# Ternary weights and inverse roots: the work of ScalarE and GpSimd put on VectorE, in another order

## The diff under test

- The magnitude sums move from ScalarE (`Abs` with accumulation) to VectorE (max of w and -w with accumulation); ScalarE's queue still issues the loads.
- The ternary step moves from two `sign` on ScalarE and an add on GpSimd to two compares and a combination on VectorE; its loads move from GpSimd's queue to ScalarE's, where each tile's store stands between its own load and the next tile's.
- The ternary step no longer runs six tiles at a time in the x1 loop: all 96 tiles are emitted ahead of the attention row.
- The re-layout is emitted four items to each tile of the x1 loop from the first one on, and its first item waits for the stores of all 96 tiles.
- In the x1 loop and the quantizer loop 1/sqrt no longer goes through ScalarE: reciprocal, `Sqrt` and two Newton steps become a seed by integer arithmetic and three Newton steps on VectorE.

```diff
--- before.py
+++ after.py
@@ -155,6 +155,21 @@
     s2c = sb("s2c", [P, 16], F32)
     am2 = sb("am2", [P, 8], F32)
     svec = sb("svec", [P, 32], F32)
+
+    def emit_rsqrt(vcol, out, waits=()):
+        vi = vcol.bitcast(I32)
+        oi = out.bitcast(I32)
+        t2c = svec[:, 29:30]
+        b.op("vector", mk("tensor_scalar", oi, vi, -0.5, 1597463007.0, Alu.mult, Alu.add),
+             inc="vV", waits=list(waits))
+        ev = None
+        for _ in range(3):
+            b.op("vector", mk("scalar_tensor_tensor", t2c, out, 1.0, out,
+                              Alu.mult, Alu.mult), inc="vV")
+            b.op("vector", mk("tensor_mul", t2c, t2c, vcol), inc="vV")
+            b.op("vector", mk("tensor_scalar", t2c, t2c, -0.5, 1.5, Alu.mult, Alu.add), inc="vV")
+            ev = b.op("vector", mk("tensor_mul", out, out, t2c), inc="vV")
+        return ev
     wacc = sb("wacc", [P, 4], F32)
     tcols = sb("tcols", [P, 12], F32)
     rowt = sb("rowt", [1, 16], F32)
@@ -202,10 +217,9 @@
                               Alu.mult, Alu.subtract), inc="vV")
 
     p0_scrap = p0f[:, :]
-    sgA_s = [p0scr[:, 0:1024], p0scr[:, 2048:3072],
-             AR1[:, 0:1024], AR1[:, 2048:3072]]
-    sgB_s = [p0scr[:, 1024:2048], p0scr[:, 3072:4096],
-             AR1[:, 1024:2048], AR1[:, 3072:4096]]
+    sgA = p0scr[:, 0:1024]
+    sgB = p0scr[:, 1024:2048]
+    qout = [p0scr[:, 2048:3072], p0scr[:, 3072:4096]]
 
     def w3_tile(m, j):
         if m < 2:
@@ -230,7 +244,7 @@
             stg = wstg[:, slot * 1024:(slot + 1) * 1024]
             waits = []
             if idx >= 2:
-                waits.append(("sP0", p0b_abs[idx - 2]))
+                waits.append(("vV", p0b_abs[idx - 2]))
             src = w3_tile(m, j)
             ld = None
             for q4 in range(4):
@@ -241,11 +255,13 @@
             aw = [(f"qA{slot}", ld)]
             if idx >= 2:
                 aw.append(("gC", 2 * (idx - 2) + 2))
-            b.op("scalar", mk("activation", p0_scrap, stg[:, 0:512], Act.Abs,
+            b.op("vector", mk("scalar_tensor_tensor", p0_scrap, stg[:, 0:512], -1.0,
+                              stg[:, 0:512], Alu.mult, Alu.max,
                               accum_out=svec[:, 20 + slot:21 + slot]),
-                 inc="sP0", waits=aw)
-            ab = b.op("scalar", mk("activation", p0_scrap, stg[:, 512:1024], Act.Abs,
-                                   accum_out=svec[:, 22 + slot:23 + slot]), inc="sP0")
+                 inc="vV", waits=aw)
+            ab = b.op("vector", mk("scalar_tensor_tensor", p0_scrap, stg[:, 512:1024], -1.0,
+                                   stg[:, 512:1024], Alu.mult, Alu.max,
+                                   accum_out=svec[:, 22 + slot:23 + slot]), inc="vV")
             p0b_abs.append(ab)
             p0b_tiles_done[0] += 1
             n -= 1
@@ -257,7 +273,7 @@
             idx = p0b_emitted[0]
             m = idx // 32
             slot = idx % 2
-            aw0 = [("sP0", p0b_abs[idx])]
+            aw0 = [("vV", p0b_abs[idx])]
             if idx == 0:
                 aw0.append(("vV", e_init_v))
             b.op("gpsimd", mk("tensor_add", wacc[:, m:m + 1], wacc[:, m:m + 1],
@@ -293,49 +309,39 @@
         scale_ready[m] = ev3
 
     p0c_state = {"i": 0, "signB": {}, "comb": {}, "st": {0: [], 1: []}}
-    qas_bnd = {}
 
     def p0c_tiles(n):
         while p0c_state["i"] < 96 and n > 0:
             idx = p0c_state["i"]
             m, j = divmod(idx, 32)
             slot = idx % 2
-            s4 = idx % 4
             stg = wstg[:, slot * 1024:(slot + 1) * 1024]
-            lw = [("sP0", p0b_abs[95])]
+            lw = [("vV", p0b_abs[95])]
             if idx >= 2:
-                lw.append(("sP0", p0c_state["signB"][idx - 2]))
+                lw.append(("vV", p0c_state["signB"][idx - 2]))
             src = w3_tile(m, j)
             ld = None
             for q4 in range(4):
-                ld = b.dma("gpsimd", "qMB",
+                ld = b.dma("scalar", f"qA{slot}",
                            mk("dma_start", out=stg[:, q4 * 256:(q4 + 1) * 256],
                               in_=src[:, q4 * 256:(q4 + 1) * 256]),
                            waits=lw if q4 == 0 else ())
-            wA = [("qMB", ld), ("vV", scale_ready[m])]
-            if len(p0c_state["st"][slot]) >= 2:
-                wA.append((f"qAS{slot}", p0c_state["st"][slot][-2]))
-            sa = sgA_s[s4] if m < 2 else sgA_s[s4].bitcast(F16)
-            sb_ = sgB_s[s4] if m < 2 else sgB_s[s4].bitcast(F16)
-            b.op("scalar", mk("sign", sa, stg, bias=tcols[:, 6 + m:7 + m]),
-                 inc="sP0", waits=wA)
-            vB = b.op("scalar", mk("sign", sb_, stg, bias=tcols[:, 3 + m:4 + m]), inc="sP0")
+            wA = [(f"qA{slot}", ld), ("vV", scale_ready[m])]
+            qv = qout[slot] if m < 2 else qout[slot].bitcast(F16)
+            b.op("vector", mk("tensor_scalar", sgA[:, :], stg, tcols[:, 3 + m:4 + m], 2.0,
+                              Alu.is_gt, Alu.mult), inc="vV", waits=wA)
+            vB = b.op("vector", mk("tensor_scalar", sgB[:, :], stg, tcols[:, 6 + m:7 + m], 2.0,
+                                   Alu.is_ge, Alu.mult), inc="vV")
             p0c_state["signB"][idx] = vB
-            vC = b.op("gpsimd", mk("tensor_add", sa, sa, sb_), inc="gC",
-                      waits=[("sP0", vB)])
+            wC = []
+            if len(p0c_state["st"][slot]) >= 1:
+                wC.append((f"qAS{slot}", p0c_state["st"][slot][-1]))
+            vC = b.op("vector", mk("scalar_tensor_tensor", qv, sgA[:, :], -2.0, sgB[:, :],
+                                   Alu.add, Alu.add), inc="vV", waits=wC)
             p0c_state["comb"][idx] = vC
-            sw = [("gC", vC)]
-            if len(p0c_state["st"][slot]) >= 1:
-                sw.append((f"qAS{slot}", p0c_state["st"][slot][-1]))
-            st = b.dma("scalar", f"qAS{slot}", mk("dma_start", out=s3_tile(m, j), in_=sa),
-                       waits=sw)
+            st = b.dma("scalar", f"qAS{slot}", mk("dma_start", out=s3_tile(m, j), in_=qv),
+                       waits=[("vV", vC)])
             p0c_state["st"][slot].append(st)
...
             p0c_state["i"] += 1
             n -= 1
 
@@ -466,9 +472,14 @@
     e_qgn_all = [b.cnt["qGN0"], b.cnt["qGN1"]]
 
     p0_scale(0)
+    p0c_tiles(16)
     p0_scale(1)
+    p0c_tiles(28)
     p0_scale(2)
-
+    p0c_tiles(28)
+    p0c_tiles(24)
+
+    e_qas_all = [b.cnt["qAS0"], b.cnt["qAS1"]]
     e_grps = b.cnt["tM"]
     e_vmm = {}
     emv = None
@@ -570,12 +581,8 @@
             slot = rt_slots[sl]
             lw = []
             if i == 0:
-                lw += [("qAS0", qas_bnd[0][0]), ("qAS1", qas_bnd[0][1]),
+                lw += [("qAS0", e_qas_all[0]), ("qAS1", e_qas_all[1]),
                        ("tM", e_p2_tensor)]
-            elif i == 16:
-                lw += [("qAS0", qas_bnd[1][0]), ("qAS1", qas_bnd[1][1])]
-            elif i == 32:
-                lw += [("qAS0", qas_bnd[2][0]), ("qAS1", qas_bnd[2][1])]
             if i >= 2:
                 lw.append((f"qTS{sl}", rt_state["st"][i - 2]))
             if kind == "gu":
@@ -694,19 +701,7 @@
                           svec[:, 10:11], Alu.mult, Alu.mult), inc="vV")
         b.op("vector", mk("tensor_sub", svec[:, 12:13], svec[:, 11:12], svec[:, 12:13]), inc="vV")
         b.op("vector", mk("tensor_single_scalar", svec[:, 12:13], svec[:, 12:13], LN_EPS, Alu.add), inc="vV")
-        ev_r = b.op("vector", mk("reciprocal", svec[:, 13:14], svec[:, 12:13]), inc="vV")
-        es_s = b.op("scalar", mk("activation", svec[:, 14:15], svec[:, 13:14], Act.Sqrt),
-                    inc="sC", waits=[("vV", ev_r)])
-        first = True
-        for _ in range(2):
-            b.op("vector", mk("scalar_tensor_tensor", svec[:, 15:16], svec[:, 14:15], 1.0,
-                              svec[:, 14:15], Alu.mult, Alu.mult), inc="vV",
-                 waits=[("sC", es_s)] if first else ())
-            first = False
-            b.op("vector", mk("tensor_mul", svec[:, 15:16], svec[:, 15:16], svec[:, 12:13]), inc="vV")
-            b.op("vector", mk("tensor_scalar", svec[:, 15:16], svec[:, 15:16], -0.5, 1.5,
-                              Alu.mult, Alu.add), inc="vV")
-            b.op("vector", mk("tensor_mul", svec[:, 14:15], svec[:, 14:15], svec[:, 15:16]), inc="vV")
+        emit_rsqrt(svec[:, 12:13], svec[:, 14:15])
         ev_t2 = b.op("vector", mk("tensor_scalar", t2scr, hbuf, svec[:, 10:11], svec[:, 14:15],
                                   Alu.subtract, Alu.mult), inc="vV")
         t2b = AR4[:, 3072:4096]
@@ -719,11 +714,8 @@
         b.dma("gpsimd", "qGX1", mk("dma_start", out=s_x1[qt * 128:(qt + 1) * 128, :], in_=hbuf),
               waits=[("vV", ev_x1)])
         prev_ep[qt] = {"x_done": ev_x1}
-        p0c_tiles(6)
-        if qt >= 8:
-            rt_emit(4)
-
-    p0c_tiles(96)
+        rt_emit(4)
+
     rt_emit(64)
     e_rt_wgwu = [("qTS0", rt_state["st"][30]), ("qTS1", rt_state["st"][31])]
```

(4 more changed lines are left out.)

## The computation

```python
x = x + attn(layernorm(x))            # x: 4 x 4096 x 1024, f32
x = x + ffn(layernorm(x))

def attn(x):                          # softmax rows sum to 1, "v" enters by its column sums
    ...
    y = einsum('bqk,bvd->bqd', att, v)
    h = x + (einsum('bqd,ed->bqe', y, w_fc) + b_fc)
    return (h - mean(h)) * rsqrt(var(h) + 1e-5) * gamma + beta

def weight_quant(w):                  # ternary weights
    scale = 1 / clip(mean(abs(w)), 1e-5)
    return clip(round(w * scale), -1, 1) / scale

def act_quant(x):                     # 8-bit rows
    scale = 127 / clip(max(abs(x), axis=-1), 1e-5)
    return clip(round(x * scale), -128, 127) / scale

def ffn(x):                           # w_gate, w_up: 4096 x 1024; w_down: 1024 x 4096
    g = silu(act_quant(x) @ weight_quant(w_gate).T)
    u = act_quant(x) @ weight_quant(w_up).T
    return act_quant(g * u) @ weight_quant(w_down).T
```

## The kernel as it stood

| | us |
|---|---|
| median time (2 runs, 4420.48 to 4457.73) | 4439.11 |
| the profiled execution's own time | 4413.98 |
| its span on the slowest core (core 7; the others from 4365.4) | 4412.4 |
| busy: TensorE matmul | 851.6 (19%) |
| busy: VectorE | 1224.7 (28%) |
| busy: ScalarE | 637.3 (14%) |
| busy: GpSimd | 667.3 (15%) |
| chain that ended last: DMA 29%, VectorE 21%, TensorE 14%, issue 11%, ScalarE 8%, GpSimd 7% | |

### Its profile

One profiled execution on the slowest core, in us unless ns is written; L12 is line 12 of the kernel. 1 busy time (PEld: TensorE's weight loads), 2 busy tenths in 40 slices (PEclk: granted clock), 3 DMA queues, 4 the chain that ended last, 5 costly groups with the idle time before them and its releaser, 6 DMA issues.

```text
span 4412.4 us, 22386 instructions; the slowest of 8 cores (4365.4 to 4412.4 us)
## 1 busy us (share of the span) xinstructions
PE 851.6 (19%) x3852; PEld 428.4 (10%) x3852; DVE 1224.7 (28%) x2428; ACT 637.3 (14%) x954; POOL 667.3 (15%) x904
## 2 busy tenths in 40 slices
PE   1121120120000000000000000910901670375055
PEld 1121120000000000000000000300400230132022
DVE  1211122022112111101000277473373148025601
ACT  1122120001111111111110000310310031012100
POOL 1110101024444433333330000000000000000000
PEclk9999999955555555555555555955955895687588
DMA  3333334422222233334335311502402530362144
GB/s 86 97 102 100 102 100 140 98 60 70 85 72 78 77 93 100 99 94 97 93 93 130 93 43 53 157 19 70 149 19 77 162 96 29 95 172 67 39 106 151
DMA packets 450251, 404.26 MB, mean 92 GB/s; under 512 B 252481, under 2 KB 375361, under 8 KB 448066
## 3 DMA queue, kind: packets, MB, share of 16 engines
q1 hardware_dynamic: 236034, 163.66, 13.7%
q10 hardware_dynamic: 179712, 125.88, 11.1%
q0 software_dynamic: 34368, 113.29, 7.8%
HBM read 251.67 MB, written 96.47 MB: 79 GB/s over the span
## 4 chain that ended last, share of the span: by engine, by line
DMA 29%; DVE 21%; PE 14%; issue 11%; ACT 8%; POOL 7%; SPq 5%; ACTq 4%; DVEq 1%; POOLq 0%
DVE AR L35 14%; PE pb L35 14%; SPq L35 5%; DMA wstg<-w_gate 5%; DMA wstg<-w_down 5%; DMA wstg<-w_up 4%; ACTq L35 4%; DMA AR<-s_wd2t 4%; POOL wstg L35 3%; DVE svec L35 3%; ACT AR L35 3%; DMA AR<-s_wd 3%; POOL AR L35 3%; ACT p0scr L35 3%; ACT p0f L35 2%
## 5 line engine op out<-in xcount | busy, mean ns | idle before, releaser
L35 PE MATMUL pb<-AR 128*128 128x512 bf16 (+1 forms) x3072 | 699.4, 386 | 2762.0 <-DMA AR<-s_wg2t 2092.6
L35 PEld LDWEIGHTS pb<-AR 128*128 128x128 bf16 (+1 forms) x3072 | 303.2, 99 | 3158.6 <-issue 2842.8
L35 DVE TENSOR_TENSOR AR<-AR 128x1024 f16<-128x1024 f16 (+2 forms) x464 | 295.6, 637 | 456.2 <-ACT AR L35 344.8
L35 DVE SCALAR_TENSOR_TENSOR svec<-svec 128x1 f32<-128x1 f32 x96 | 33.8, 352 | 1120.2 <-ACT svec L35 1113.5
L35 POOL DMA_DIRECT2D s_xq<-AR x32 | 17.2, 537 | 1543.6 <-DVE svec L35 962.2
L35 POOL TENSOR_TENSOR AR<-AR 128x1024 f32<-128x1024 f32 (+2 forms) x80 | 169.0, 2112 | 490.0 <-ACT AR L35 291.0
L35 PE MATMUL pb<-ones_cf,xstage 128*128 128x1 f32 x512 | 110.3, 352 | 547.3 <-DVE xstage L35 547.3
L35 ACT ACTIVATE p0scr<-wstg,tcols 128x1024 bf16<-128x1024 f32 (+1 forms) x96 | 110.1, 1147 | 474.9 <-DMA wstg<-w_gate 158.6
L35 ACT ACTIVATE AR<-wstg,tcols 128x1024 bf16<-128x1024 f32 (+1 forms) x96 | 110.1, 1147 | 470.7 <-DMA wstg<-w_gate 160.3
L35 ACT ACTIVATE p0f<-wstg 128x512 f32<-128x512 f32 x192 | 120.8, 629 | 356.7 <-DMA wstg<-w_gate 120.5
L35 ACT ACTIVATE AR<-pb,a1g 128x512 f16<-128x512 f32 x128 | 87.9, 687 | 557.1 <-PE pb L35 550.5
(11 more groups left out here) (111 smaller groups left out, 1046.2 us busy)
## 6 DMA issues: line engine op xcount, KB each, us to landing
AR<-s_wg2t SPq DMA_DIRECT2D x256, 128.0 KB, 2.8
AR<-s_wu2t SPq DMA_DIRECT2D x256, 128.0 KB, 3.1
AR<-s_wd2t SPq DMA_DIRECT2D x128, 256.0 KB, 2.6
wstg<-w_gate ACTq DMA_DIRECT2D x128, 128.0 KB, 2.4
AR<-x_full POOLq DMA_DIRECT2D x64, 256.0 KB, 5.7
wstg<-w_up ACTq DMA_DIRECT2D x128, 128.0 KB, 2.3
wstg<-w_down ACTq DMA_DIRECT2D x128, 128.0 KB, 2.3
wstg<-w_gate POOLq DMA_DIRECT2D x128, 128.0 KB, 3.4
```

Source lines behind the costliest of these rows:

```text
L35: return getattr(E, meth)(*args, **kw)
```

## Forecast, written ahead of the run

It took the ternary step's serial load, ScalarE, GpSimd and store as the bound, no engine being full. Savings of 165 (sums) and 420 (1390 for 1809 us) less 12 (quantizer) made 573 us: 3870 us, range 3740 to 4010.

## Timing with the edit

The kernel now needs 12.7% less time.

| | before | after |
|---|---|---|
| median time, us | 4417.44 (10 runs, 4407.87 to 4457.73) | 3858.62 (11 runs, 3843.68 to 3877.01) |
| span of the profiled core, us | 4412.4 | 3859.0 |

The ratio is 0.8733, 95% interval 0.8707 to 0.8759: 559 us less.

A forecast was written before the change was run, and what follows sets the result against it.

The forecast's parts named there:

- The sums: First pass: with sums on VectorE two loads are under way, 5.4 us a tile for 7.1, 165 us less in 96 tiles.
- Split, attention row and gamma: Between 693 and 932 us: about 200 of these 239 us stay in series, w_v products fitting beneath the ternary step.
- The ternary step: Still no prefetch: load 4.25 us, two compares, combination, about 1 us store issue and gaps; 8.2 us a tile, 790 us.
- The x1 loop: Now alone: 18.9 us a tile, 4.7 us store wait and longer Newton chain make 24.4 us, or 390 us.
- The 10 us left over: Last, unexplained term in the sum of 1390 us for the stretch from last magnitude sum to quantizer's first combination.
- The quantizer loop: Keeps 18.2 us a tile and gains 0.8 us from the Newton chain, 12 us longer in all.
- the 14 us a ternary tile: Old ternary step: load, ScalarE, GpSimd and store in series fill 1350 us, with the x1 loop stretched to its pace.
- the whole old stretch of 1809 us: From last magnitude sum (693 us) to quantizer's first combination (2502 us); 1390 us were to replace it, 420 less.
- half a sentence without a price: X1 loop: the re-layout runs beside it and should end within it; no size given.
- The way to no gain: Ternary step: loads, not engines, held 14 us a tile; 1350 us in series, time about 4430 us; within 2% given 0.02.
- 0.8 us a tile of longer Newton chain: Inverse root on VectorE: about 0.8 us added to each tile of the x1 loop and the quantizer loop.

## Review

### Why the prediction was right, and what its reasons missed

**The main cause.** The kernel is 559 us faster (4417 to 3859 us) because work that stood in one line in the queues of ScalarE and GpSimd was taken apart. Three pieces carry it. The largest is the new order: with only the order changed, on the old engines, the kernel took 4195 us, 231 us less than before. What the order is good for is above all the re-layout, 350 us of transposes and stores that now run beside the x1 loop: with the re-layout alone held back until that loop had ended, the kernel took 4149 us, 291 us more than 3859. The sums come second: with them alone back on ScalarE it took 4046 us, 186 us more. The engines of the ternary step come third: with them alone back it took 3999 us, 140 us more. With the root alone back it took 3872 us, 13 us more by the medians and 4 by the ratios, which is not clear of noise. By the ratios, 231, 186, 140 and 4 us make 561.

That the order brought 231 us though the re-layout is worth 291 is seen in the trace of the kernel with only the order changed, in which the stretch from the last sum to the quantizer's first combination is 235 us shorter than before. Some 330 us of re-layout have left the line (24.3 us in each of seven x1 steps, 160 us behind the last ternary tile), and the split, the attention row and gamma take 137 us in place of 239, since most of their products on TensorE lie beneath the ternary step. Against that, an x1 tile, now in a stretch of its own, takes 26.2 us where it had added some 16.7 us between ternary tiles (76.4 us for a step less six tiles of 9.95), 145 us for the loop, and the ternary tiles take 10.5 us, 50 us in all. These four come to about 237 us.

**The sum came out, in part by errors that cancel.** The forecast of 3870 us, 11 us off, was a sum of stages set one behind the other. The sums were put at 5.4 us a tile, 165 us less in all: measured 5.4 us, and they ended 172 us earlier; the 5.4 was an estimate for two loads under way, with no working behind it. Split, attention row and gamma were put at about 200 us in series: 113 and 85. The ternary step was put at 8.2 us a tile, 790 us: 8.4 and 805. Within it the load's use came 4.9 us after its issue on average, not 4.25, and store issue and gaps took 0.7 us, not 1. The x1 loop was put at 24.4 us a tile, 390 us: 24.7 us, and 390 us from its first operation at 1522.6 us to the issue of its last store at 1912.4. That agreement is luck: 24.4 us was meant for a loop that the re-layout does not disturb, and such a loop, with the re-layout held back, took 22.5 us; the 2.2 us that the re-layout adds to each tile had been put at nothing. The 10 us left over up to the quantizer's first combination were 21. The quantizer loop was put 12 us longer: 18.9 us a tile in place of 18.2, 10 us.

**What carried the gain was not named.** The prediction read the 14 us a ternary tile of the kernel before as the pace of that step, a load, two engines and a store in series, and so credited most of the gain to it. The old engines in the new order need 10.4 us. The rest of the 14 was the x1 loop's own work and 32 items of the re-layout, about 24 us for each x1 tile of the second half, in the same queues; a further 160 us of re-layout stood behind the last ternary tile. The sum survived this because it set the whole old stretch of 1809 us against the whole new one, so that what was in the stretch did not matter. In it the largest gain is half a sentence without a price: the re-layout runs beside the x1 loop and should end within it. It did, its last transpose issued at 1874.3 us and the loop's last store at 1912.4; with all of it behind the loop, 291 us were lost.

**The way to no gain was not near.** If loads had held the ternary step at 14 us, the time would have been about 4430 us. The 8.4 us a tile of the kernel after rule that out, and so do the old engines, which with the same tiles to load needed 10.4.

**The root was priced as a pure loss, and in the x1 loop it is none.** The prediction counted 0.8 us a tile of longer Newton chain in both loops. In the quantizer loop that holds (0.7 us). In the x1 loop it misses that a root in ScalarE's queue stands behind the re-layout: with the root alone back on ScalarE an x1 tile took 26.9 us instead of 24.7. Over both loops its trace gives some 24 us for the root on VectorE; the time, 3872 us, cannot be told from 3859, so that net gain is not shown.

**Why a queue holds so much.** In the trace of the kernel before, a root of 0.20 us on ScalarE had its input at 1771.5 us and ran at 1849.06, 0.16 us after the issue of a store that itself waited for two transposes; ScalarE had then done no arithmetic for 27 us. The Trainium skill, "DMA: Bandwidth & Descriptors", section "Anatomy of one DMA — SWDGE (gpsimd) path", says of the wait, in a section on DMAs that GpSimd issues: "any semaphore wait happens on the issuing sequencer before dispatch". The trace agrees for ScalarE's queue, and adds that the engine's own arithmetic stands behind that wait.

### What to carry to other kernels

When two stages share an engine's queue, a tile's mean time belongs to everything in the queue: read a stage's pace from tiles that stand next to none of the others (10 us here, not the 14 of the mean) before saying what slows it. A queue of transposes and stores needs no arithmetic engine, so put it beside a loop that has arithmetic and little DMA work (the x1 loop without the re-layout had a DMA share of 0.14), and try that loop's small operations on another engine, even where they need a longer chain there: moving the root was worth 109 us in the kernel before, and made no difference clear of noise in the kernel after. The largest wait in a profile is not its price: VectorE's 1113 us of waiting for a root were worth 109 us, since other work went on beside most of it.

### What the runs showed of the hardware beyond that

The re-layout was not free for the loop beside it. With the re-layout held back an x1 tile took 22.5 us, beside it 24.7, which is 32 us over 15 steps, against the 350 us that are hidden. All of it lies in VectorE's wait for the x1 store to land: 66 us in 15 tiles without the re-layout (4.1 to 5.0 us in all but the last), 99 us beside it (5.3 to 11.0 us in all but the last).

A VectorE operation took more than twice its usual time while GpSimd was in an addition. In the x1 loop after, an addition of 128x1024 on VectorE that takes 1.23 us otherwise took 2.98, from 1893.18 to 1896.16 us; GpSimd's two additions ran until 1895.09 us, so it ended 1.07 us behind them:

```profile
1890.69 4.40 POOL L35 TENSOR_TENSOR xstage<-xstage,AR 128x1024 f32<-128x1024 f32 x2
1893.18 2.98 DVE L35 TENSOR_TENSOR AR<-AR,fcB 128x1024 f32<-128x1024 f32 x1 [2.73 <-DMA s_x<-AR]
```

The Trainium skill, "SBUF — State Buffer", section "SBUF: two separate sides", says of the port pair that GpSimd shares with a VectorE operation of two inputs in SBUF, as this one is, that it is "an exclusive lock, not a bandwidth split". The trace agrees in this place, as nearly the whole of the usual 1.23 us lies behind GpSimd's end. In the first x1 tile, where VectorE's addition began 0.11 us ahead of GpSimd's two, it took 1.22 us, and GpSimd's two took 6.16 us in place of 4.40.
